# One placing product moved from the middle to the end of a block of TensorE's work in a graph layer

### What does this kernel compute?

```python
xn = _layernorm(x)                                     # 6250 nodes x 256
# graph part: mean of neighbours over 200,000 edges, sorted by dst
msg_sum = segment_sum(xn[src], dst); mean = msg_sum / maximum(cnt, 1)
g = relu(relu(mean @ W_l.T + b_l + xn @ W_r.T) @ W_ln.T + xn)
# mixing part: linear attention over all nodes, then gelu(. @ w1 + b1) @ w2 + b2 + xn
x = x + g + mix(xn)
# mixture of experts: 8 experts, the top 2 of each row, and a shared one
xf = _layernorm(x)
x = x + gelu(xf @ W1s + b1s) @ W2s + b2s + routed(xf)
```

### What was edited?

The placing product of the iteration's first group is issued at the end of the first half of the pair's work, where it stood behind the fourth block of first-layer products. The waits and the product itself are the same. It acts on tiles that have a pair; the other branch is unchanged, and where no edges are left (the last tiles) the call does nothing.

```diff
                 def first_half():
                     for j in range(4):
                         pair_up(p, j)
-                    place_group(0)
                     transpose_xf(p)
                     for j in (4, 5):
                         pair_up(p, j)
                     for j in (0, 1):
                         pair_down(p, j)
                     logits(p)
                     for j in (6, 7):
                         pair_up(p, j)
+                    place_group(0)
```

### What did one profiled run look like?

How to read it: one execution, slowest core, us unless ns; L and a number is a source line. 1 busy time by engine, 2 the same in 40 slices (tenths; PEclk the granted TensorE clock), 3 DMA queues, 4 the chain that set the end, 5 groups by cost and what they waited for, 6 DMA issues and landing times.

```text
span 2633.1 us, 53592 instructions
## 1 busy us (share of the span) xinstructions
PE 2089.3 (79%) x12774; PEld 1638.6 (62%) x12775; DVE 1036.8 (39%) x3887; ACT 815.3 (31%) x1916; POOL 1784.4 (68%) x1790
## 2 busy tenths in 40 slices
PE   0687766766688888898988889898988888887998
PEld 0344444554466767676766667676767667657887
DVE  7654443334333433434433333334434333333111
ACT  3244412222223233333323232333323232323332
POOL 3677767777777777777777777777777777751121
PEclk9899967777789989898989999898989899888999
DMA  8333434434555555555656555555656555544774
GB/s 262 114 106 106 121 108 118 117 111 117 153 156 171 170 156 179 148 177 148 180 152 179 163 162 179 149 177 147 178 150 182 158 170 175 151 117 147 225 220 101
DMA packets 257543, 408.02 MB, mean 155 GB/s; under 512 B 70081, under 2 KB 188033, under 8 KB 256866
## 3 DMA queue, kind: packets, MB, share of 16 engines
q0 software_dynamic: 95360, 232.54, 32.5%
q1 hardware_dynamic: 155506, 166.45, 19.6%
q10 hardware_dynamic: 6384, 6.42, 0.7%
HBM read 364.26 MB, written 41.01 MB: 154 GB/s over the span
## 4 chain that ended last, share of the span: by engine, by line
PE 42%; issue 18%; POOL 14%; DVE 13%; DMA 6%; DVEq 4%; SPq 1%; ACT 1%; POOLq 1%
POOL region L543 12%; PE p_y L1702 7%; PE p_h L1659 6%; PE p_agg L1502 4%; PE p_agg L1466 4%; PE p_y L1665 3%; PE p_a L1691 3%; PE p_h L1831 3%; DMA out_rows<-wkv_s,stok_s 2%; PE p_t L1505 2%; PE p_a L1649 1%; PE p_agg L1857 1%; PE p_a L1633 1%; PE p_c L1642 1%; PE p_a L1631 1%
## 5 line engine op out<-in xcount | busy, mean ns | idle before, releaser
L543 POOL DMA_INDIRECT region<-xn_d,idx_s x1568 | 1497.3, 955 | 528.1 <-issue 456.6
L1502 PE MATMUL p_agg<-part_s,placehot 128*128 128x258 f32 x448 | 180.1, 490 | 295.4 <-DVE part_s L989 295.3
L1466 PE MATMUL p_agg<-region,winhot 128*32 128x258 f32 x3136 | 265.4, 419 | 103.6 <-DMA region<-xn_d,idx_s 90.3
L1702 PE MATMUL p_y<-region 128*128 128x256 f32 x1280 | 306.5, 388 | 0.0
L1502 PEld LDWEIGHTS p_agg<-part_s,placehot 128*128 128x128 f32 x448 | 85.2, 227 | 344.4 <-DVE part_s L989 340.5
L1702 PEld LDWEIGHTS p_y<-region 128*128 128x128 f32 x1280 | 247.5, 196 | 50.8 <-ACT region L705 15.8
L724 ACT ACTIVATE work<-p_h,b1s_s 128x128 f32<-128x128 f32 x392 | 112.1, 369 | 520.8 <-PE p_h L1659 520.8
L989 DVE COPY part_s<-p_agg 128x258 f32<-128x258 f32 x224 | 95.6, 427 | 422.9 <-issue 215.1
L1691 PE MATMUL p_h<-wkv_s,region 128*128 128x256 f32 x960 | 230.8, 391 | 1.1 <-ACT wkv_s L711 0.8
L1466 PEld LDWEIGHTS p_agg<-region,winhot 128*32 128x32 f32 x3136 | 100.6, 115 | 205.3 <-issue 157.6
L1659 PE MATMUL p_h<-xft_s,w1s_s 128*128 128x128 f32 x1568 | 205.2, 288 | 0.0
(11 more groups left out here) (276 smaller groups left out, 3079.1 us busy)
## 6 DMA issues: line engine op xcount, KB each, us to landing
region<-in_w1p SPq DMA_DIRECT2D x56, 1024.0 KB
region<-in_w2p SPq DMA_DIRECT2D x56, 1024.0 KB
region<-xn_d,idx_s POOLq DMA_INDIRECT x1568
rows_s<-slot_d SPq DMA_DIRECT2D x40, 258.0 KB
region<-in_x SPq DMA_DIRECT2D x7, 896.0 KB, 5.2
xn_d<-region ACTq DMA_DIRECT2D x7, 896.0 KB, 8.0
rows<-in_x SPq DMA_DIRECT2D x49, 128.0 KB
xnr_s<-xn_d SPq DMA_DIRECT2D x49, 128.0 KB
```

The source lines that it names most:

```text
L543: pool.indirect_dma_start(out=ring[b][:, u, 0:D], out_offset=None, in_=xn_d, in_offset=IND(ap=idx_s[b][:, u:u + 1], axis=0)).then_inc(s_ro ...
L1466: m = mm(p_win[j * WIN:(j + 1) * WIN, :], winhot[:, b % 2, PARTS[j][r], :], ring[b][:, PARTS[j][r], :], start=r == 0, stop=r == len(PARTS[ ...
L1502: mm(p_place, placehot[:, b % 2, :], part_s[:, :], start=True, stop=True).then_inc(S["placed"], 1)
L1702: m = mm(p_y[:, h, :], hid2_s[:, j, h * P:(h + 1) * P], w2p_s[0][:, j, :], start=j == 0 and h == 0, stop=j == KF - 1, skip_group_check=True)
```

### What were the times without the change?

| | |
|---|---|
| median of 3 (lowest to highest) | 2636.43 us (2629.93 to 2637.36) |
| the profiled execution, its time and span | 2634.87 us, 2633.1 us |
| TensorE, GpSimd, VectorE, ScalarE busy | 79%, 68%, 39%, 31% |
| GpSimd L543 gather: mean of one, with its issue gap of 0.30 us | 0.955 us, 1.255 us (x1568) |
| GpSimd L565 scatter of slots; L574 add of a pair: mean of one, gap ahead 0.30 us | 0.999 us (x98); 1.619 us (x80) |
| VectorE's copies of group 0 to part_s in consecutive steps, start | 1407.24, 1450.33, 1492.65, 1535.10 us |
| TensorE waits for part_s before L1502 | 295.3 us in 102 waits |
| VectorE L1197 (choice) waits for the logits, L1622 | 49.3 us in 36 waits |
| VectorE L1095 (entry of the pair) waits for the add's DMA | 111.8 us in 37 waits |
| L1691, eight products, at 1542.02 us | 1.97 us |
| busy of 200 us, 1400 to 1600: TensorE, GpSimd; granted clock | 169.38, 150.13 us; 0.92 |

### What was predicted before the run?

Two almost equal loops set the pace: GpSimd's work of 41.5 us in a 42.6 us step. 42.6 - 1.4 + 1.8 = 43.0 us; +0.4 x 36, some 14, rounded to 9, gave 2645 us, range 2608 to 2665.

### Faster or slower?

Run time went up by 2.5%.

The kernel after takes 2702.02 us (2698.59 to 2705.07), beside 2636.17 us before (2629.93 to 2642.75): ratio 1.025, 95% interval 1.0237 to 1.0263. It is slower by 66 us, where 9 us were forecast.

A forecast was written before the change was run, and what follows sets the result against it.

The forecast's parts named there:

- the two loops: Pair step: GpSimd's own work, 41.5 us, and the loop through TensorE's window sums, almost as long; the step takes 42.6 us.
- the wait moves to the second placing product: TensorE's 5.47 us wait before the first placing product goes; some 5 us, instead of 0.21, comes before the second.
- what the low clock costs: Behind the second placing product, TensorE returning at the lower clock makes the path to group 2's window sum 1.8 us longer.
- what the earlier logits give: VectorE's wait for the logits, 49.3 us in 36 times, goes; the loop gets 1.4 us a step shorter.
- GpSimd's lead: GpSimd's lead over 36 pair steps with edges absorbs part of the loss, some 14 us, rounded down to 9.
- The other side: New wait too short to lower the clock: step falls towards GpSimd's 41.5 us, about 2611 us; faster by over 0.3%: 0.32.

### Why the direction was right and the size wrong

**The main cause.** The change moved TensorE's wait from the first placing product of a step to the second. Behind the wait TensorE runs at 1.2 GHz, and behind the second product lies the work that GpSimd waits for: the matmuls up to the window sum of group 2. From VectorE's copy of group 1 to that sum it took 6.74 us a step before and 9.33 us after. With that wait filled by products that nobody reads, and the changed order kept, the stretch took 6.96 us and the kernel 2627.2 us, where the changed one takes 2702.0 and the one before, beside it, 2640.3. The Trainium skill, TensorE: Matmul & The Clock Gate, section "What's actually happening", puts it that the throttled clock is the default and that activity releases it. The trace agrees: the granted clock was 0.50 behind a wait of 6.8 us, and 1.00 throughout in the step shown where the wait was filled.

**Right: the two loops, almost equally long.** The prediction set GpSimd's own work, 41.5 us a step (its terms add up to 41.6), against a step of about 42.6 us, and read both rightly; over the steps with a pair the mean was 42.42 us. With so little between them, 2 us more on the loop through TensorE had to show.

**Right: the wait moves to the second placing product.** Said was some 5 us there, with VectorE held until the add's DMA lands. It was 6.8 us in the step shown after the change and 7.4 on average. The window sum of group 1 was said to come about 5 us earlier and came 7.6 us earlier (1.5 us behind the copy of group 0, where it had been 9.1). That helped nothing, as GpSimd then waited longer for the sum of group 2.

**Wrong, and the larger step: what the low clock costs, put at 1.8 us.** It was 2.59 us a step. The prediction took the loss at the old place, 1.6 to 2.2 us (1.23 us for 0.70, then 3.07 for 1.97), as the loss at the new one. With the old wait filled by products that nobody reads, the old place's loss comes out at 2.15 us. At the new place the low clock lasts longer behind the wait: on average 5.3 us, where it was 4.3 us before (in the steps shown 5.7 and 3.8). Work at half the clock loses half of that time, 2.7 and 2.15 us by this estimate, near what was measured. At the new place it falls on sixteen L1702 matmuls, 5.92 us for 3.62. A longer wait is not the reason: with the product placed right behind the logits the second wait was 5.8 us on average, as long as the wait at the old place before, and the stretch still took 9.25 us. Why the low clock lasts longer there was not tried and stays open.

**Wrong: what the earlier logits give, put at 1.4 us.** It was 0.61 us. The 1.4 us are VectorE's idle time that the logits ended, 49.3 us in 36 waits, shared out over 36 steps. But the two longest of these waits belong to the last two pairs, behind the last placing product (2353.46 us), where no edges are left and the change does nothing. The kernel after has them too, with 5.73 and 4.17 us:

```profile
2364.36 0.17 DVE L1197 COPY rt_s<-p_c 128x8 f32<-128x8 f32 x1 [5.55 <-PE p_c L1622]
...
2392.58 0.17 DVE L1197 COPY rt_s<-p_c 128x8 f32<-128x8 f32 x1 [4.17 <-PE p_c L1622]
```

Over the 37 steps of the loop VectorE was idle for 1.06 us ahead of that line before the change, and for 0.45 us after it, when the logits have long been done: that rest is its own issue time. The difference is the 0.61 us. The prediction had named 0.8 to 1.4 us, and its sum took the upper end.

**Wrong, and without a row behind it: 14 us rounded down to 9 because GpSimd's lead absorbs a part.** It absorbed nothing: GpSimd's waits for window sums grew by 69.4 us and the span by 68.9. The sum was a step of 42.6 us, less 1.4 for the logits, plus 1.8 for the clock, so +0.4 us a step. With the measured terms it is -0.61 + 2.59 = +1.98 us, and 36 times that are 71 us, near the measured 66. The form of the sum held. Its two terms have opposite signs and were each off by 0.8 us in the same direction, so that +0.4 stood where +2 was measured. The range, up to 2665 us, was also narrower than the prediction's own bounds: 0.8 us won and 2.2 us lost make 1.4 us a step, which is about 2687 us.

**The other side** of the prediction was a new wait too short to lower the clock, and 2611 us. It wasn't too short: the stretch behind it was over 8 us in 37 of 38 steps. With the wait filled, the same order came to 2627.2 us: faster than before, as that sentence had it, but again by less.

### What carries over to other kernels?

A wait of TensorE that is moved takes its low clock along, so ask what stands behind it in the new place, and price it there by that work's duration at full and at half clock. The mean granted clock doesn't tell what that costs: 0.93 before and 0.92 with the product placed right behind the logits, and yet 2.4% between the two. When the gain and the loss of a change are of opposite sign and both near 2 us in a step, read each from the steps that the change acts on: idle time put down to a releaser also holds the engine's issue time (0.45 of 1.06 us here), and only the rest can be won. Of the places tried for the unfilled wait, the dear ones left all of it ahead of the critical work. Divided between the two places it was cheapest: with the product halfway the kernel took 2633.0 us, 0.27% less than before.

### What was not expected of the hardware?

- More work made the kernel faster: with 28 more matmuls a step, 6.2 us of them, in the moved wait it was 75 us faster than the changed kernel and 0.5% faster than the one before. The granted clock between 800 and 2300 us was 1.00, where it was 0.89 in the changed kernel and 0.93 before.
- A wait of about 2 us was in part of the steps followed by the low clock. With the wait filled at the old place (2645.3 us), TensorE's waits ahead of the second placing product were mostly 1.2 to 2.8 us; in 18 of 38 steps the stretch behind, to the window sum of group 2, took over 8 us instead of 6.7. With the product halfway (2633.0 us), of the steps with waits of 2.0 to 2.3 us some had 6.7 us there and some 8.4. The same wait had both outcomes; what decides between them was not tried.
- A f32 product of 128x256 shows as two matmuls of 0.22 us each in the trace (28 in 6.21 us), so eight matmuls in it are four products, and an estimate that takes each matmul for a product comes out at half.
